# Handing q and k from tile to tile inside SBUF instead of through DRAM, in a four-layer diffusion transformer

## The diff under test

q and k no longer pass through DRAM. Twelve transfers a unit, one for each pair of parts and half of the heads, each read 64 partitions of PT (of q and of k one part, 512 bytes each) and write eight rows of QKH of 8 KB. PT holds q and k parts in an order that lets one access pattern take part i of q and part j of k. QKH has five buffers instead of four, with q and k interleaved by head. The features are sorted by half of the heads first. The row maxima are transposed per sequence, so that MT is 32 x 256 and not 64 x 128. Gates are fetched for two groups at once. The first part is split at the end of the step in which q and k are projected, and its transfers are issued there, a step earlier. In the step of each engine the order changes: the transfers of the maxima come first on SyncE, the transpose of the maxima comes before the second block of scores on TensorE, the MLP's parts move. MODW moves into the space of the later layers' weights, whose load waits for its last use.

```diff
-PAIRS = 6
-SPLIT = ((0, 3), (3, 5), (5, 6))
-ROWS = HD * PAIRS
+PAIRS = (((0, 0),), ((1, 0), (0, 1), (1, 1)), ((2, 0), (0, 2)))
+NPAIRS = sum(len(p) for p in PAIRS)
+ROWS = HD * NPAIRS
-BUFS = 4
+BUFS = 5
-STORES = 16 * 2 * len(SPLIT)
-LOADS = 16 * SETS
+MOVES = 16 * SETS * NPAIRS
...
-        PT = sb("PT", [D, 2, PARTS, 2 * TOK], BF16)
-        QKH = sb("QKH", [N, BUFS, 2, HS, TOK], BF16)
+        PT = sb("PT", [D, 2, 2 * PARTS, TOK], BF16)
+        QKH = sb("QKH", [N, BUFS, HS, 2, TOK], BF16)
...
+        def parts(u, k):
+            return PT[:, u.apar, PARTS - 1 - k:PARTS + 1 + k:1 + 2 * k, :]
...
-            def loads(u):
-                a = u.n("att")
-                stored(sp, u, 1)
-                wait(sp, "st_psum", 4 * (a - BUFS + 1))
-                rows = p_dram[u.buf].rearrange("c x (d s j) t -> s (x d) c (j t)", d=HD, s=SETS)
-                for s in range(SETS):
-                    sp.dma_start(QKH[HALF * s:HALF * s + ROWS, u.buf, :, :, :].rearrange("r c j t -> r c (j t)"), rows[s])\
-                      .then_inc(qk_in[u.apar], 16)
...
-            def stores(u, part):
+            def moves(u, k):
                 a = u.n("att")
-                wait(sp, ("part1", "part2", "part3")[part], a + 1)
-                if part == 0 and a >= BUFS:
-                    sp.wait_ge(qk_in[u.apar], LOADS * (u.aturn - BUFS // 2 + 1))
-                store_k(u, part)
-                store_q(u, PARTS - 1 - part)
+                wait(sp, ("part1", "part2", "part3")[k], a + 1)
+                if k == 0:
+                    wait(sp, "st_psum", 4 * (a - BUFS + 1))
+                at = HD * sum(len(p) for p in PAIRS[:k])
+                for x, (i, j) in enumerate(PAIRS[k]):
+                    for s in range(SETS):
+                        row = HALF * s + at + HD * x
+                        sp.dma_start(QKH[row:row + HD, u.buf, :, :, :].rearrange("r j c t -> r (j c t)"),
+                                     PT[HALF * s:HALF * s + HALF, u.apar, PARTS - 1 - i:PARTS + j + 1:1 + i + j, :])\
+                          .then_inc(qk_in[u.apar], 16)
...
             def step(s):                                   # SyncE
-                if attending(s.load):
-                    loads(s.load)
-                if attending(s.split):
-                    stores(s.split, 0)
                 if attending(s.soon):
                     maxima(s.soon)
-                if s.late and s.late.p["gate"] is not None:
-                    gates(s.late)
                 if attending(s.split):
-                    stores(s.split, 1)
-                    stores(s.split, 2)
+                    moves(s.split, 1)
+                    moves(s.split, 2)
+                if attending(s.ahead):
+                    moves(s.ahead, 0)
+                if s.now and s.now.p["gate"] is not None and s.now.i % 2 == 0:
+                    gates(s.now)
...
                 if now:                                    # TensorE, in its step
                     shifted(s.now, 1)
-                elif s.now:
-                    hidden(s.now, 1)
+                if soon:
+                    m_transpose(s.soon, s)
                 if scored:
                     scores(s.next, 1)
-                if soon:
-                    m_transpose(s.soon, s)
                 if old:
                     project_out(s.old)
...
-    by_width = np.arange(D).reshape(H, HD).T.reshape(-1)
+    by_width = np.arange(D).reshape(SETS, HS, HD).transpose(0, 2, 1).reshape(-1)
```

More of the change, by code:

```diff
@@ L121, in __init__ @@
         self.old, self.late, self.now, self.soon = [static(n + k) for k in (-2, -1, 0, 1)]
-        self.next, self.load, self.split, self.ahead, self.stat = [static(n + k) for k in (2, 3, 4, 5, 6)]
+        self.next, self.split, self.ahead, self.stat = [static(n + k) for k in (2, 4, 5, 6)]
 FIRST, LAST = -6, UNITS + 1
@@ L175, in build @@
         XNT = sb("XNT", [D, XBUFS, TOK])
-        GATE = sb("GATE", [N, 2, GB, D])
+        GATE = sb("GATE", [N, 2, 2 * GB, D])
         WORK = sb("WORK", [D, 4, 2 * TOK])
         QKT, T1, T2, R1 = [WORK[:, k, :] for k in range(4)]
-        PT = sb("PT", [D, 2, PARTS, 2 * TOK], BF16)
-        QKH = sb("QKH", [N, BUFS, 2, HS, TOK], BF16)
-        QH, KH = QKH[:, :, 0, :, :], QKH[:, :, 1, :, :]
+        PT = sb("PT", [D, 2, 2 * PARTS, TOK], BF16)
+        QKH = sb("QKH", [N, BUFS, HS, 2, TOK], BF16)
+        QH, KH = QKH[:, :, :, 0, :], QKH[:, :, :, 1, :]
         VXA = sb("VXA", [N, 2, GB, VT, VSTEP])
@@ L186, in build @@
         MHL = sb("MHL", [N, SETS, MROWS, GB * HS], BF16)
-        MT = sb("MT", [MROWS * GB * H, N], BF16)
+        MT = sb("MT", [MROWS * H, GB * N], BF16)
         PR = sb("PR", [N, GB, H * N])
@@ L198, in build @@
         GATEW = HT[:, :, :, :].rearrange("p u c t -> p (u c t)")[:, 0:NGATE * D]
-        MODW = sb("MODW", [D, 2, NMOD * D])
+        MODW = W[:, 2:4, :].rearrange("p l c -> p (l c)")[:, 0:2 * NMOD * D].rearrange("p (a c) -> p a c", a=2)
         CST = sb("CST", [C, B, 6])
@@ L210, in build @@
         gate_dram = nc.dram_tensor("gate_rows", (B, NGATE * D), F32, kind="Internal").ap()
-        p_dram = nc.dram_tensor("parts", (BUFS, 2, PAIRS, D, TOK), BF16, kind="Internal").ap()
         SC = ctx.enter_context(nc.psum_tensor("SC", [N, SETS, 512], F32))
@@ L219, in build @@
         P = ctx.enter_context(nc.psum_tensor("P", [N, 512], F32))
-        XBM = XB[0:MROWS * GB * H, 0:N // 2].bitcast(BF16)
+        XBM = XB[0:MROWS * H, 0:N].bitcast(BF16)
         XBX, QKV = XB[:, 0:TOK], QK[:, 0:TOK]
@@ L235, in build @@
         w_in = [ctx.enter_context(nc.semaphore(f"s_w_in{i}")) for i in range(NLAYER)]
-        parts_out = [ctx.enter_context(nc.semaphore(f"s_parts_out{i}")) for i in range(2)]
         qk_in = [ctx.enter_context(nc.semaphore(f"s_qk_in{i}")) for i in range(2)]
@@ L247, in wait, with moved, both @@
                 eng.wait_ge(S[name], value)
-        def stored(eng, u, more=0):
+        def moved(eng, u, more=0):
             if u.aturn + more > 0:
-                eng.wait_ge(parts_out[u.apar], STORES * (u.aturn + more))
+                eng.wait_ge(qk_in[u.apar], MOVES * (u.aturn + more))
+        def parts(u, k):
+            return PT[:, u.apar, PARTS - 1 - k:PARTS + 1 + k:1 + 2 * k, :]
+        def both(t):
+            return t.rearrange("p (c t) -> p c t", c=2)
         def wl(layer, at, width=D):
@@ L282, in _ @@
             sp.dma_start(gate_dram, G[:, 1, :]).then_inc(S["gate_out"], 16)
-            sp.wait_ge(S["minus_set"], 2)
+            sp.wait_ge(S["minus_set"], 1)
+            sp.wait_ge(S["const_set"], 11)
             def gates(u):
-                wait(sp, "x_ready", u.n() - 1 + GROUPS)
-                wait(sp, "gate_in", 16 * u.n("gated"))
-                if u.n("gated") == 0:
+                wait(sp, "x_ready", u.n() - 2 + GROUPS)
+                pair = u.n("gated") // 2
+                wait(sp, "gate_in", 16 * pair)
+                if pair == 0:
                     sp.wait_ge(S["gate_out"], 16)
                 at = u.p["gate"] * D
-                sp.dma_start(GATE[:, u.par, :, :],
-                             gate_dram[u.seq():u.seq() + GB, at:at + D].partition_broadcast(N)).then_inc(S["gate_in"], 16)
-            def loads(u):
-                a = u.n("att")
-                stored(sp, u, 1)
-                wait(sp, "st_psum", 4 * (a - BUFS + 1))
-                rows = p_dram[u.buf].rearrange("c x (d s j) t -> s (x d) c (j t)", d=HD, s=SETS)
-                for s in range(SETS):
-                    sp.dma_start(QKH[HALF * s:HALF * s + ROWS, u.buf, :, :, :].rearrange("r c j t -> r c (j t)"), rows[s])\
-                      .then_inc(qk_in[u.apar], 16)
+                sp.dma_start(GATE[:, pair % 2, :, :],
+                             gate_dram[u.seq():u.seq() + 2 * GB, at:at + D].partition_broadcast(N)).then_inc(S["gate_in"], 16)
             def maxima(u):
@@ L308, in maxima @@
                 for s in range(SETS):
[L309 to L324, removed]
-            def stores(u, part):
-                a = u.n("att")
-                wait(sp, ("part1", "part2", "part3")[part], a + 1)
-                if part == 0 and a >= BUFS:
-                    sp.wait_ge(qk_in[u.apar], LOADS * (u.aturn - BUFS // 2 + 1))
-                store_k(u, part)
-                store_q(u, PARTS - 1 - part)
+                    row, many = HALF * s + ROWS, MROWS * HS
@@ new lines, in maxima @@
+                    sp.dma_start(QH[row:row + MROWS, u.buf, :, :], MT[many * s:many * s + many, :])\
+                      .then_inc(S["max_in"], 16)
+            def moves(u, k):
+                a = u.n("att")
+                wait(sp, ("part1", "part2", "part3")[k], a + 1)
[8 more added lines that the diff above has]
+                          .then_inc(qk_in[u.apar], 16)
@@ L355, in _ @@
             for layer in range(1, NLAYER):
+                if layer == 2:
+                    sp.wait_ge(S["mod_psum"], 2)
```

(99 more changed lines are left out.)

## The computation

```python
def attend(xn, src):                                  # xn, src are (B, L, 128)
    q, k, v = heads(xn @ wq), heads(src @ wk), heads(src @ wv)      # 16 heads of 8
    if layer in (2, 3): q, k = rope(q), rope(k)       # layer 3: self-attention only
    a = softmax(einsum('bhnd,bhsd->bhns', q, k) * 8 ** -0.5)
    return merge(einsum('bhns,bhsd->bhnd', a, v)) @ wo
x = x + gate * attend(mod(ln(x)), mod(ln(x)))         # self
x = x + gate * attend(mod(ln(x)), context)            # cross
x = x + gate * (gelu(mod(ln(x)) @ w1 + b1) @ w2 + b2) # MLP
```

## Baseline

| what | us |
|---|---|
| median of 2 runs | 985.13 (977.44 to 992.83) |
| profiled execution, its own time | 974.42 |
| its span in the trace | 972.5 |
| TensorE matmul busy | 803.7 (83%) |
| VectorE busy | 556.4 (57%) |
| ScalarE busy | 530.1 (55%) |
| GpSimd busy | 463.4 (48%) |
| SyncE's DMA queue, share of 16 DMA engines | 52.1% |

### Profiler output for the unedited kernel

The page is one execution under the profiler, slowest core; times in us unless marked ns, Lnnn a source line. Parts: engine busy times, 40 slices in busy tenths (PEclk is TensorE's granted clock), DMA queues, the critical chain, the costliest instruction groups (busy, mean ns, idle before and its releaser), DMA issues.

```text
span 972.5 us, 27145 instructions
## 1 busy us (share of the span) xinstructions
PE 803.7 (83%) x10716; PEld 595.5 (61%) x10716; DVE 556.4 (57%) x1424; ACT 530.1 (55%) x940; POOL 463.4 (48%) x761
## 2 busy tenths in 40 slices
PE   2555898888878877988777898899878999998987
PEld 2333666666656665766665676767755655665667
DVE  6654686554247776544347897753345676565321
ACT  0133677557446666657424676656533455676553
POOL 2542565434755555434653545443643334455354
PEclk9756899769989999769977999966989999999589
DMA  9287778740178778640175676750055456686002
GB/s 301 56 264 164 163 168 163 152 95 3 47 165 171 172 153 157 137 94 4 43 166 122 153 155 149 156 109 3 2 141 120 112 137 141 138 161 122 19 18 75
DMA packets 147202, 118.41 MB, mean 122 GB/s; under 512 B 39572, under 2 KB 133093, under 8 KB 146565
## 3 DMA queue, kind: packets, MB, share of 16 engines
q1 hardware_dynamic: 144939, 112.09, 52.1%
q10 hardware_dynamic: 2138, 4.59, 1.3%
HBM read 69.17 MB, written 46.42 MB: 119 GB/s over the span
## 4 chain that ended last, share of the span: by engine, by line
PE 46%; DMA 18%; DVE 11%; issue 8%; POOL 7%; SPq 5%; ACT 5%; POOLq 0%; DVEq 0%; ACTq 0%
DMA QKH<-MT 11%; PE SS L789 11%; PE O L789 9%; PE P L789 8%; PE SC L789 6%; DMA parts<-PT 5%; PE QK L789 4%; DVE MX L713 3%; PE P L934 2%; PE XB L820 2%; ACT PR L440 2%; POOL X L559 2%; SPq L310 2%; PE P L928 2%; SPq L322 1%
## 5 line engine op out<-in xcount | busy, mean ns | idle before, releaser
L713 DVE TENSOR_REDUCE MX<-SC 128x8 f32<-128x1024 f32 (+1 forms) x256 | 257.6, 1006 | 219.0 <-PE SC L789 218.4
L440 ACT ACTIVATE PR<-SS 128x1024 f32<-128x1024 f32 (+1 forms) x224 | 229.3, 1024 | 196.7 <-PE SS L789 195.3
L789 PE MATMUL SS<-QKH 50*77 50x128 bf16 (+1 forms) x2048 | 116.9, 241 | 67.5 <-DMA QKH<-MT 61.0
L541 POOL TENSOR_SCALAR XN<-X,MV,RSTD 128x128 f32<-128x128 f32 x192 | 152.4, 803 | 10.0
L789 PEld LDWEIGHTS SS<-QKH 50*77 50x77 bf16 (+1 forms) x2048 | 70.9, 114 | 135.5 <-issue 63.8
L559 POOL TENSOR_TENSOR X<-X,YT 128x256 f32<-128x256 f32 x96 | 69.9, 728 | 126.6 <-DVE YT L664 72.1
L789 PE MATMUL O<-PR,VXA 77*32 77x128 f32 (+1 forms) x3072 | 128.6, 308 | 0.0
L556 POOL TENSOR_TENSOR YT<-YT,GATE 128x256 f32<-128x256 f32 x56 | 40.8, 728 | 166.3 <-DVE YT L664 116.5
L789 PE MATMUL SC<-QKH 48*128 48x77 bf16 (+1 forms) x2048 | 101.1, 225 | 21.2 <-DVE MX L713 17.5
L447 ACT ACTIVATE HT<-SS,MLPB 128x256 f32<-128x256 f32 x128 | 53.8, 472 | 91.2 <-PE SS L789 90.7
L789 PEld LDWEIGHTS SC<-QKH 48*128 48x128 bf16 x2048 | 67.2, 105 | 57.6 <-DVE MX L713 28.3
(11 more groups left out here) (109 smaller groups left out, 1226.0 us busy)
## 6 DMA issues: line engine op xcount, KB each, us to landing
QKH<-parts SPq DMA_DIRECT2D x128, 384.0 KB, 5.9
parts<-PT SPq DMA_DIRECT2D x96, 192.0 KB, 3.3
parts<-PT SPq DMA_DIRECT2D x96, 128.0 KB, 2.9
GATE<-gate_rows SPq DMA_DIRECT2D x56, 128.0 KB, 3.7
parts<-PT SPq DMA_DIRECT2D x96, 64.0 KB, 3.9
W<-in_w SPq DMA_DIRECT2D x4, 1024.0 KB, 8.5
parts<-PT SPq DMA_DIRECT2D x32, 115.5 KB, 5.4
parts<-PT SPq DMA_DIRECT2D x32, 77.0 KB, 3.0
```

Source lines behind the costliest of these rows:

```text
L440: act.activation(dst, SS[0:u.T, :, :], ACT.Exp, **more).then_inc(S["p_ready"], 1)
L541: last = pool.tensor_scalar(XN[:, b, :], X[:, u.seq(b), :], MV[:, b, 0:1], RSTD[:, b:b + 1], ALU.subtract, ALU.mult)
L713: dve.tensor_reduce(dst, SC[:, :, 0:HG * u.T].rearrange("p s (j k) -> p s j k", j=HG), AX.X, ALU.max)\
L789: return pe.matmul(o, l, r, start=start, stop=stop, **more)
```

## Forecast, written ahead of the run

TensorE was taken as the busiest engine, 803.7 of 972.5 us. From 985 us, 41 for the maxima wait and 4 for the new order were subtracted, giving 940 us; range 900 to 1055, 8 times in 10.

## Timing with the edit

Change in run time: +2.0%.

The changed kernel took 992.12 us (median of 11 runs, 976.32 to 1013.85), the kernel before 968.64 us in the runs beside it (10 runs, 953.08 to 992.83). The ratio is 1.0195 with a 95% interval of 1.0114 to 1.0276: about 2% slower.

What follows compares the result with a forecast made beforehand.

Steps and rivals of the forecast that it cites:

- The transfers are hidden with room to spare: In SyncE's step, the new q and k transfers, spread over sixteen engines, take 5.3 us of a 9.6 us step.
- Twelve issues of about 0.4 us stay hidden on SyncE: On SyncE, twelve transfer issues a unit instead of eight, about 0.4 us each, add no time.
- The wait for the maxima goes, two thirds of 61 us: TensorE's 61.0 us wait for row maxima goes, saving 41 us; VectorE's maxima take over part.
- The rival: Transfers writing eight partitions run on eight engines, 10.7 us a unit, more than the step: about 1055 us; slower: 0.32.

## Afterwards

### Why the prediction was wrong

The prediction said 940 us, between 900 and 1055, and faster with a chance of 0.54. The time, 992 us, lies in the range, on the other side of before. The sum started from 985 us, the median of two runs; ten runs of the same kernel gave 969.

**Main cause.** The twelve transfers a unit meet two walls one behind the other, and both are in how q and k are handed over, not in the bytes or in the order of work. First, each transfer writes its 64 KB to only eight rows: with the same bytes and pieces written to sixteen rows of half the length a transfer the kernel took 921.5 us instead of 992.1. Second, there are twelve of them on one issuing engine: with six transfers of twice the size, again to sixteen rows, it took 837.0 us. Both runs leave the rows in a scrambled order, so they time the transfers and are not kernels to use. With both walls away, the same bytes in the same order of work took 135 us less than the kernel before (971.9 us beside it).

**"The transfers are hidden with room to spare": wrong.** The forecast spread the packets of a unit over sixteen DMA engines and so came to 5.3 us of a step of 9.6 us. The price of a packet came out close, 53 ns against 55.7 ns assumed, but by luck: it was taken from the packets of the way through DRAM, and the 512-byte pieces of the new transfers took 31 ns when q was moved alone and 28 ns in transfers to sixteen rows. The spread was wrong: 8 to 11 packets were in flight for most of the time, and the queue had something in flight for 97% of a steady stretch. From 310 to 420 us the queue took 55.4% of sixteen engines for 115 transfers, 9.6 units: 0.554 x 110 x 16 / 9.6 = 102 us of engine time a unit, which is 6.4 us on sixteen engines but about 11 us with the 9.1 that were in flight on average while any was. That is more than the step. Halving the pieces with the number of issues unchanged (q alone) brought 900.8 us. The Trainium skill, in "DMA: Bandwidth & Descriptors", section "Why a DMA increments its semaphore by 16 and not by 1", says that a transfer runs on the largest number of engines, up to 16, that divides the slowest dimension of both sides; with eight rows on one side that is eight. This case's traces agree: 8 to 11 packets were in flight here, and with sixteen rows and 128 KB a transfer 16 to 21 for half of the time in which any was. The updates that the transfers leave on their semaphores agree too: 9 for each transfer to eight rows (6912 for 768), 16 for each to sixteen rows (12288 for 768) and 3 for each of the maxima, which has two rows (384 for 128), as one for each engine in use and one for the rest of the sixteen would give. What the runs do not part is what the fewer engines cost and what the crowding of pieces at the same rows costs: the run with sixteen rows also halved the bytes that a row gets in one transfer, and q alone, eight rows of half the length, had its pieces at 31 ns too.

**"Twelve issues of about 0.4 us stay hidden on SyncE": wrong, and by these runs the larger miss.** The price is that of the stores to DRAM (medians 0.38 and 0.48 us) and the loads from it (0.38 us); the transfers of the maxima, SBUF to SBUF like the new ones, took 0.62 us each in the same trace and were the right row. The new issues cost 0.62 us, whether one moves 64, 128 or 256 pieces. Fourteen a unit kept SyncE issuing without a pause for 9.41 us of a step of 9.50. Over the kernel its issues for q, k, maxima and gates took 624 us instead of 357. With the rows spread over sixteen and all twelve issues kept, issuing was 44% of the chain that ended last; with six it was 1%.

**"The wait for the maxima goes, two thirds of 61 us": wrong.** It grew to 87 us, since the maxima land behind up to twelve transfers of the step. With the maxima issued by ScalarE on its own queue the wait fell to 17 us, but the kernel took 1056 us, because ScalarE's exponentials then came late (TensorE waited 77 us for them). With six transfers to sixteen rows, and the maxima still on SyncE's queue, the wait was 7.7 us: it followed from the two walls.

**The rival was the right one, and was given too little weight.** The forecast named "eight partitions, so eight engines, 10.7 us a unit" and priced it at 1055 us. Its mechanism is borne out, by 9 updates a transfer and about 11 us a unit on the queue; the time was 63 us less than its price, and of the issues it said nothing. Not every phase lost: in the profiled executions two late ones were 5 and 8 us shorter than before, while the first three were 9 to 15 us longer. A change that writes eight rows at a time, with no row of the trace that shows such a write, should have been held as likely as the other case.

**The order of work was not the loss.** The same order allows 837 us once the two walls are away. What it is worth by itself stays open: with the DRAM way put back into it the kernel took 1065 us, but there the loads stood behind the maxima, and TensorE waited 121 us for them.

### What to carry to other kernels

Price a new transfer by its shape before its bytes: how many rows it writes, and what an issue of that kind costs on the engine that issues it. Add up the issues of one step on that engine, and if they come near the length of the step, fewer and larger transfers are worth more than fewer bytes. When one wall is taken away, look at the chain again before calling the rest small: here the second wall was worth more (85 us, with the first already gone) than the first (71 us).

### What the runs showed of the hardware

- The price of one issue of these SBUF to SBUF transfers did not follow the pieces: medians of 0.613 us with 64, 0.620 with 128, 0.618 with 256.
- Pieces of 512 bytes from SBUF to SBUF took 54 ns in transfers to eight rows of 8 KB and 28 ns in the same number of transfers to sixteen rows of 4 KB (means of the span). With q alone (eight rows of 4 KB) they took 31 ns, with half of the transfers (eight rows of 8 KB) 44 ns, and with six transfers of 128 KB (sixteen rows of 8 KB) 52 ns. So in these five runs the price went with the bytes that one transfer sends to a row, and not with the number of rows; what makes it so is not shown. In the last of them it bound little: DMA stood for 5% of the chain.
- TensorE's granted clock repaid the waits that were taken away. In the changed kernel it stood at the half level (1.2 GHz instead of 2.4) for 208 us after the first 84 us, in the kernel before for 206 us; in the kernel with six transfers for 11 us. The same 10780 matmuls were busy for 809.9 us in the changed kernel and 733.5 us with six transfers. In the changed kernel it fell at 298.6 us, while TensorE stood idle for 5.3 us, waiting for q and k, and its mean from 301 to 315 us was 0.74; sixteen matmuls of the MLP took 3.50 us at 302.3 us, and 1.95 us at 284.4 us, before the wait. So some of the 155 us are the clock's, not the wait's own.
